# A graph network layer: own part written by ScalarE, range check on GpSimd and TensorE, output norm on ScalarE

## The diff under test

TensorE no longer adds the own part to a bank by three products with the identity: ScalarE keeps it in fp32 (`own`) and writes it into the bank (`seed`) before the gather of the next step. In the rich step two fp32 products replace six bf16 ones. The table's parts hold only the neighbours' half. The range check leaves ScalarE and VectorE: GpSimd compares with both bounds (`see_range`) and TensorE counts the misses with twelve one-column products. The output's norm goes from VectorE to ScalarE, with a shift that VectorE makes. GpSimd's residual parts and range passes come ahead of the power of their step. The rich weights come in a row ahead of the rich accumulations.

```diff
         def count_rich(G):
             nc.tensor.wait_ge(rich_done, G.n)
+            nc.tensor.wait_ge(seen_done, G.n)
+            for jb in range(NH):
+                cols = slice(jb * P, (jb + 1) * P)
+                for h in range(NH):
+                    nc.tensor.matmul(unfit_ps[:, jb:jb + 1], mask[:, G.par, h, cols], ones[:, 0:1], start=(h == 0), stop=False)
+                    nc.tensor.matmul(unfit_ps[:, jb:jb + 1], reached[:, 0, h, cols], minus_one[:, :], start=False, stop=False)
+                    nc.tensor.matmul(unfit_ps[:, jb:jb + 1], reached[:, 1, h, cols], ones[:, 0:1], start=False, stop=(h == NH - 1))
...
         def gather(G, T):
...
-            wait(pe, gelu_done, T.s - T.bank_back + 1)
             if T.levels is None:
+                wait(pe, gelu_done, T.s - T.bank_back + 1)
+                pe.wait_ge(sel32_done, G.n)
                 for h in range(NH):
-                    for part in range(3):
-                        pe.matmul(pre[T.bank][:, 0:T.kn, :], sel[:, G.par, h, :],
-                                  tab[:, G.par, part, h, O:2 * O].unsqueeze(1).to_broadcast([P, T.kn, O]),
-                                  start=(h == 0 and part == 0), stop=False, skip_group_check=True)
+                    pe.matmul(pre[T.bank][:, 0:T.kn, :], sel32[:, G.par, h, :], own[:, G.par, h, :].unsqueeze(1).to_broadcast([P, T.kn, O]),
+                              start=(h == 0), stop=False, skip_group_check=True)
             else:
-                for part in range(3):
-                    pe.matmul(pre[T.bank][:, :, :].rearrange("p (k h) o -> p k h o", h=NH), ident[:, :],
-                              tab[:, G.par, part, :, O:2 * O].unsqueeze(1).to_broadcast([P, 2, NH, O]),
-                              start=(part == 0), stop=False, skip_group_check=True)
+                pe.wait_ge(seed_done, (S - 1) * (G.n - 1) + T.bank + 1)
...
         def table_hi(G, s_free):
...
-            nc.scalar.copy(tab[:, G.par, 0], tab_ps[:, :, :]).then_inc(hi_done, 1)
+            nc.scalar.copy(own[:, G.par], tab_ps[:, :, O:2 * O]).then_inc(own_done, 1)
+            nc.scalar.copy(tab[:, G.par, 0], tab_ps[:, :, 0:O]).then_inc(hi_done, 1)
...
+        def seed(G, T):
+            nc.scalar.wait_ge(bits_set, 1)
+            nc.scalar.wait_ge(own_done, G.n)
+            wait(nc.scalar, gelu_done, T.s - T.bank_back + 1)
+            nc.scalar.copy(pre[T.bank][:, :, :].rearrange("p (k h) o -> p k h o", h=NH),
+                           own[:, G.par].unsqueeze(1).to_broadcast([P, 2, NH, O])).then_inc(seed_done, 1)
...
-        def see_range(G, side):
-            act = nc.scalar
...
-            ins = act.activation(signs[:, side], adj_sb[:, G.par], ACT.Sign, bias=below[:, side:side + 1], accum_out=seen[:, side:side + 1])
...
+        def out_norm(G):
+            act = nc.scalar
+            act.wait_ge(shift3_done, G.n)
+            for h in range(NH):
+                last = act.activation(y[:, G.par, h, :], y[:, G.par, h, :], ACT.Identity, bias=shift3[:, h:h + 1], scale=rstd3[:, h:h + 1])
+            last.then_inc(y_done, 1)
...
+        def see_range(G, side, at):
+            pool = nc.gpsimd
+            wait(pool, acc_done, at)
+            pool.wait_ge(adj_in[G.par], 16 * G.m)
+            wait(pool, richat_psd, G.n - 1)
+            pool.tensor_tensor(pool_carrier[:, side:side + 1], minus_half[:, 0:1], minus_half[:, 0:1], ALU.mult)
+            ins = pool.tensor_scalar(reached[:, side], adj_sb[:, G.par], (SMALLEST, LARGEST)[side], None, ALU.is_ge)
+            if side:
+                ins.then_inc(seen_done, 1)
...
         def pe_graph(g, c):
...
                 if i == 1 and there(g, c + 1):
+                    count_rich(graph(g, c + 1))
                     table_less(graph(g, c + 1), 0, hi_done, less_hi)
                 if i == 1 and there(g, c):
                     rich_rank_products(graph(g, c))
-                if i == 1 and there(g, c + 1):
-                    count_rich(graph(g, c + 1))
...
         def act_graph(g, c):
...
+                if i == 0 and there(g, c - 4):
+                    out_norm(graph(g, c - 4))
+                if i == 1 and there(g, c):
+                    copy_adj_r(graph(g, c))
+                if i == 3 and there(g, c + 1):
+                    copy_sel(graph(g, c + 1))
+                if there(g, c, i + 1) and i + 1 != S - 1:
+                    seed(*step(g, c, i + 1))
                 if there(g, c, i):
                     square(step(g, c, i)[1])
...
         def pool_graph(g, c):
             for i in range(S):
                 if i == 0 and there(g, c - 3):
-                    residual(graph(g, c - 3), 1, accs_before(g, c, i))
-                if i == 1 and there(g, c - 3):
-                    residual(graph(g, c - 3), 2, accs_before(g, c, i))
+                    residual(graph(g, c - 3), 2, accs_before(g, c, i + 1))
+                if i == 1 and there(g, c + 2):
+                    see_range(graph(g, c + 2), 0, accs_before(g, c, i + 1))
                 if i == 2 and there(g, c - 2):
-                    rstd_update(graph(g, c - 2))
+                    residual(graph(g, c - 2), 0, accs_before(g, c, i + 1))
+                if i == 2 and there(g, c + 2):
+                    see_range(graph(g, c + 2), 1, 0)
                 if i == 3 and there(g, c - 2):
-                    residual(graph(g, c - 2), 0, accs_before(g, c, i))
-                if i == 3 and there(g, c - 3):
-                    rstd_out(graph(g, c - 3))
+                    residual(graph(g, c - 2), 1, accs_before(g, c, i + 1))
                 if there(g, c, i):
                     rsqrt(step(g, c, i)[1])
+                if i == 1 and there(g, c - 2):
+                    rstd_update(graph(g, c - 2))
+                if i == 2 and there(g, c - 3):
+                    rstd_out(graph(g, c - 3))
...
         def dve_graph(g, c):
...
-                if i == 0 and there(g, c - 4):
-                    out_norm(graph(g, c - 4))
...
-                    check_range(graph(g, c + 1))
-                if i == 3:
-                    rich_part(g, c)
+                if i == 3 and there(g, c):
+                    rich_weights(graph(g, c), KTOT * (2 * g + c - 1))
...
-                if i < 3 and there(g, c, i - 4):
+                if there(g, c, i - 4):
                     G, T = step(g, c, i - 4)
                     for q in range(T.kn):
-                        acc_slot(G, T, q, G.n - 2)
+                        acc_slot(G, T, q, G.n - 1 if T.levels is None else G.n - 2)
+                        if i == 3 and q == 0 and there(g, c + 1):
+                            keep_weights(graph(g, c + 1), KTOT * (2 * g + c - 1) + (S - 1) * BASE_TILES)
+                        if i == 3 and q == 1 and there(g, c - 3):
+                            out_shift(graph(g, c - 3))
```

More of the change, by code:

```diff
@@ L86, in gnn_kernel @@
         upto_row = sb("upto_row", [P, N], bf16)
-        one_two = sb("one_two", [P, 2], bf16)
+        minus_one = sb("minus_one", [P, 1], bf16)
         order = sb("order", [P, NH, N])
@@ L126, in gnn_kernel @@
         rank_t = sb("rank_t", [P, 2, NH, N], bf16)
-        tab = sb("tab", [P, 2, 3, NH, 2 * O], bf16)
+        tab = sb("tab", [P, 2, 3, NH, O], bf16)
+        own = sb("own", [P, 2, NH, O])
         adj_n = sb("adj_n", [P, NH, N])
@@ L140, in gnn_kernel @@
         weight_i = sb("weight_i", [P, NH, 8], i32)
[L141 to L144, removed]
+        reached = sb("reached", [P, 2, NH, N], bf16)
         top = sb("top", [P, 2, NH, 2, EXTRACTED])
@@ L149, in gnn_kernel @@
         agg_t = sb("agg_t", [P, NH, P])
-        over = sb("over", [P, 3 * NH + 2])
+        over = sb("over", [P, 4 * NH])
         least = sb("least", [P, 2])
-        limit = sb("limit", [P, 3 * NH + 2])
+        limit = sb("limit", [P, 4 * NH])
         rich = sb("rich", [P, NH, 2], bf16)
@@ L158, in gnn_kernel @@
         sel = sb("sel", [P, 2, NH, P], bf16)
-        sel32 = sb("sel32", [P, NH, P])
+        sel32 = sb("sel32", [P, 2, NH, P])
         sel_t = sb("sel_t", [P, 2, NH, P])
@@ L186, in gnn_kernel @@
         rstd3 = sb("rstd3", [P, NH])
+        shift3 = sb("shift3", [P, NH])
         y = sb("y", [P, 2, NH, O])
         carrier = sb("carrier", [P, 6])
-        over_by = sb("over_by", [P, 3 * NH + 2])
+        pool_carrier = sb("pool_carrier", [P, 2])
+        over_by = sb("over_by", [P, 4 * NH])
         over1 = sb("over1", [P, 1])
@@ L207, in gnn_kernel @@
         sel_ps = small_ps[:, N:N + P].bitcast(bf16).rearrange("p (h j) -> p h j", h=NH)
-        counts_ps = small_ps[:, N + P:N + P + 3 * NH]
-        degrees_ps = small_ps[:, N + P:N + P + 6 * NH].rearrange("p (a s) -> p a s", a=2)
-        twice_ps = degrees_ps[:, 1, 0:NH]
+        counts_ps = small_ps[:, N + P:N + P + 4 * NH]
+        unfit_ps = counts_ps[:, 3 * NH:4 * NH]
         upto_ps = counts_ps[:, NH:3 * NH].rearrange("p (h a) -> p h a", h=NH)
@@ L229, in gnn_kernel @@
         tab_psd = sem("tab_psd")
+        own_done = sem("own_done")
```

(125 more changed lines are left out.)

## What the kernel has to compute

```python
# x: (32, 256, 128), adj: (32, 256, 256), sparse, diagonal set
m_j = einsum('bnd,do->bno', x, W1[:D])              # a neighbour's part
m_i = einsum('bnd,do->bno', x, W1[D:])              # a node's own part
pre = m_j[:, None, :, :] + m_i[:, :, None, :] + b1
msg = gelu(layernorm(pre, g1, be1))                 # for every pair (i, j)
agg = einsum('bijo,bij->bio', msg, adj)
updated = layernorm(concat([x, agg]) @ W2 + b2, g2, be2)
out = layernorm(x + updated)                        # no scale, no shift
```

## The kernel as it stood

| | before |
|---|---|
| median of 3 runs | 557.58 us (557.53 to 558.4) |
| profiled execution, own time | 557.71 us |
| its span in the profile | 555.9 us |
| TensorE matmul busy | 490.0 us (88%) |
| VectorE busy | 495.1 us (89%) |
| ScalarE busy | 475.4 us (86%) |
| GpSimd busy | 255.9 us (46%) |
| gelu L579, mean of one | 577 ns, x128 |
| range pass L609, mean of one | 731 ns, x64 |
| table copies L563, mean of one | 576 ns, x64 |
| VectorE's range instructions L798, L800, L788, mean of one between 200 and 300 us | 216, 155, 160 ns |

### One profiled run, no edit

One profiled execution on the slowest core, in us unless ns is written; L12 is line 12 of the kernel. 1 busy time (PEld: TensorE's weight loads), 2 busy tenths in 40 slices (PEclk: granted clock), 3 DMA queues, 4 the chain that ended last, 5 costly groups with the idle time before them and its releaser, 6 DMA issues. The chain is left out here.

```text
span 555.9 us, 19126 instructions
## 1 busy us (share of the span) xinstructions
PE 490.0 (88%) x5284; PEld 389.5 (70%) x5284; DVE 495.1 (89%) x2150; ACT 475.4 (86%) x1986; POOL 255.9 (46%) x320
## 2 busy tenths in 40 slices
PE   0389999999999999999999999999999999999950
PEld 0167777777877777777877777778777777777740
DVE  1548999999999999999999999999999999999972
ACT  0279999999999999999999999999999999999841
POOL 3012255454555454544454554544545545445553
PEclk9989999999999999999999999999999999999975
DMA  4011011121111211122111112212112112211110
GB/s 104 0 49 48 22 50 32 58 58 57 57 55 30 56 38 47 57 57 57 57 40 45 55 30 57 57 57 57 55 30 57 32 53 57 57 48 30 31 29 22
DMA packets 36764, 26.16 MB, mean 47 GB/s; under 512 B 2688, under 2 KB 36736, under 8 KB 36736
## 3 DMA queue, kind: packets, MB, share of 16 engines
q1 hardware_dynamic: 36736, 25.83, 16.6%
HBM read 21.63 MB, written 4.19 MB: 46 GB/s over the span
## 5 line engine op out<-in xcount | busy, mean ns | idle before, releaser
L656 POOL TENSOR_TENSOR rstd<-var,minus_half 128x4 f32<-128x4 f32 (+1 forms) x128 | 136.4, 1066 | 249.8 <-ACT var L573 246.6
L456 PEld LDWEIGHTS pre<-tab,onehot 128*128 128x128 bf16 x2880 | 171.8, 98 | 27.1 <-issue 0.6
L456 PE MATMUL pre<-tab,onehot 128*128 128x128 bf16 x2880 | 181.9, 219 | 0.0
L569 ACT ACTIVATE squares<-pre 128x128 bf16<-128x128 f32 x480 | 127.3, 290 | 20.3 <-PE pre L456 20.2
L851 DVE SCALAR_TENSOR_TENSOR pre<-pre,rstd,g1o 128x128 f32<-128x128 f32 x480 | 135.1, 347 | 0.0
L569 ACT ACTIVATION_READ_ACCUMULATOR squares<-pre 128x1 f32 x480 | 106.5, 222 | 0.0
L875 DVE SCALAR_TENSOR_TENSOR agg<-msg,wgt,agg 128x128 f32<-128x128 f32 x320 | 91.7, 343 | 0.0
L446 PE MATMUL pre<-tab,ident 128*128 128x512 bf16 x288 | 78.6, 382 | 1.7 <-ACT msg L579 1.7
L579 ACT ACTIVATE msg<-pre 128x512 f32<-128x512 f32 (+1 forms) x128 | 73.9, 577 | 0.3 <-PE pre L464 0.3
L464 PE MATMUL pre<-bias_rows,ones 128*128 128x512 bf16 (+1 forms) x128 | 46.9, 367 | 1.3 <-DVE pre L851 0.9
L609 ACT ACTIVATE signs<-adj_sb,below 128x512 bf16<-128x512 f32 x64 | 46.8, 731 | 0.0
(11 more groups left out here) (163 smaller groups left out, 1069.7 us busy)
## 6 DMA issues: line engine op xcount, KB each, us to landing
adj_sb<-in_adj SPq DMA_DIRECT2D x32, 256.0 KB, 2.8
xt_sb<-in_xt SPq DMA_DIRECT2D x32, 128.0 KB, 2.3
xt_late<-in_xt SPq DMA_DIRECT2D x32, 128.0 KB, 2.1
x_sb<-in_x SPq DMA_DIRECT2D x32, 128.0 KB, 2.3
out<-y SPq DMA_DIRECT2D x32, 128.0 KB, 2.6
w<-in_L_gnn_W SPq DMA_DIRECT2D x2, 128.0 KB, 2.3
bias<-in_L_gnn_b SPq DMA_DIRECT2D x2, 64.0 KB, 3.7
bias<-in_L_gnn_be SPq DMA_DIRECT2D x1, 64.0 KB, 4.5
```

The lines of the kernel that those rows point to most:

```text
L456: last = pe.matmul(pre[T.bank][:, q, :], pick, tab[:, G.par, part, jb, 0:O], start=False, stop=(jb == NH - 1 and part == 2), skip_group_ch ...
L569: last = nc.scalar.activation(squares[:, T.buf, q, :], pre[T.bank][:, q, :], ACT.Square, accum_out=ssq[:, T.buf, q:q + 1])
L656: pool.tensor_tensor(rstd[:, T.buf, 0:kn], var1[:, T.buf, 0:kn], minus_half[:, 0:kn], ALU.pow).then_inc(rstd_done, 1)
```

## Expected

No engine alone bounded the loop before; ScalarE would after, at 15.0 + 0.3 = 15.3 us. With waits, 15.55 us per graph against 16.0 saves 13.5 us over some 30 graphs: 544 us, range 533 to 559.

## Measured

The kernel needs nearly the same time, 0.48% less.

The changed kernel takes 555.19 us (552.69 to 555.93, six runs) against 557.56 us before in the same comparison: a ratio of 0.9952, 95% interval 0.993 to 0.9975. It is 0.5% faster, by 2.4 us where 13.5 were forecast. The profiled execution took 555.25 us, its span is 553.5 us.

The account below looks back on a forecast made before the run.

Parts of the forecast that it names:

- TensorE and VectorE lose about 1 us of work per graph: Steady loop, per graph: TensorE net some 1.1 us less work, VectorE about 1.0 us less.
- ScalarE becomes the bound: Steady loop: ScalarE's work does not fall, so it bounds the loop, at about 15.3 us per graph.
- ScalarE's work grows by 0.2 to 0.4 us to about 15.3 us: ScalarE per graph: seeds and norms added, range passes and table-copy time saved; net 0.2 to 0.4 us more.
- Its waits shrink from 1.0 to about 0.3 us: ScalarE's idle time per graph falls from 1.0 to about 0.3 us, giving 15.55 us per graph against 16.0.
- GpSimd has half its time free: In the steady loop before the change, GpSimd was taken to have half its time free.
- The rival, GpSimd's passes stretching VectorE's work: Strongest way to end slower: stretched SBUF-only work and a gelu-gather link, 0.3 us more per graph, 567 us; slower 0.13.
- 0.45 us per graph over some 30 graphs, 13.5 us: Whole run: 15.55 us per graph against 16.0, over some 30 graphs, saves 13.5 us, 544 us in all.

## Afterwards

### Why the prediction had the direction right and the gain wrong

The main cause of the small gain: the output's norm, moved to ScalarE, has to wait there for a chain through GpSimd and VectorE, 0.44 us per graph, on the engine that has become the fullest. With the power at the end of GpSimd's part of that chain moved ahead in GpSimd's list, and nothing else changed, the kernel took 536.68 us instead of 555.19, and the wait was gone.

That the time went down at all is luck as far as the forecast goes: it reasoned on the steady loop, one graph after another in the middle of the run, and there the period, the time from one graph to the next, was 15.76 us before and after.

- *TensorE and VectorE lose about 1 us of work per graph.* Right for TensorE, with 4.4 us less busy in 64 us, which is 1.1 us per graph. VectorE lost 3.3 us, 0.8 per graph, a little less than the 1.0 forecast. VectorE's wait for TensorE's count products, 0.6 us per graph before, went.
- *ScalarE becomes the bound.* Right: with the wait gone, one copy more on it, 0.60 us in its own row, raised the time by 16.3 us, 0.52 us per graph.
- *ScalarE's work grows by 0.2 to 0.4 us to about 15.3 us.* The number is nearly right, and by luck. By the busy time and the period of 15.76 us it grew by 0.43 us, from 14.74 to 15.17 (59.85 and 61.60 us of 64). But the forecast's own terms, three seeds (the copies that write the own part into the banks) of 0.58 us and a norm pair of 0.65 against two range passes of 0.73 and 0.2 to 0.4 for the table copies, add up to 0.5 to 0.7 us and not to 0.2 to 0.4. With that, and its period of 16.0 us before, it would have promised 0.2 us per graph or nothing. Two terms were sized too small as well: the seed takes 615 ns, and the norm pair 0.88 us. Queued instructions overlap, so the means overstate what they add: from start to start, in the changed kernel, the seed at 261.95 us took 0.52 us and the norm pair at 265.74 us 0.78. The base was rough: 64 us hold 4.06 graphs, so the period before was 15.76 us, not 16.0.
- *Its waits shrink from 1.0 to about 0.3 us.* This is the step that failed. They went from 1.02 to 0.59 us. The wait for TensorE's gather did go, but a new one of 0.44 us came in, so ScalarE's waits lost 0.43 us where its work gained 0.43 us, and the period stayed where it was. The wait could be read from the diff: the norm stands early in ScalarE's list, its shift needs GpSimd's power, and that power stands behind a residual part, a range pass and another power. The residual part is released by ScalarE's update norm, which stands only one step (5.08 us) ahead of the output's norm in ScalarE's own list.
- *GpSimd has half its time free.* True as a share, but it says nothing of a chain. A range pass takes 1.52 us, and the four instructions ahead of the output's power took 3.4 us together. With the passes cut to an eighth of their columns, and the order left as it was, the time was 538.41 us: a shorter chain cures the wait as well as an earlier power does. The Trainium skill, "GPSIMD Engine Reference", section Engine selection, has one-input elementwise add, multiply or max on GpSimd at roughly line rate; the comparison with a constant here took 1.52 us for 512 columns and 0.40 us for 64, about 2.5 ns a column, and VectorE's comparison of the same 512 columns with zero took 0.42 us, so for a comparison the measurement decides: it is much slower.
- *The rival, GpSimd's passes stretching VectorE's work.* It happens but was not the cause. With the passes cut, VectorE was busy 59.31 of 64 us instead of 61.25 in the kernel with the power ahead, and the time was no better (538.41 against 536.68 us), as VectorE was not the bound. The Trainium skill, "SBUF — State Buffer", section Who interferes with whom, says that GpSimd shares a port pair with VectorE, and that where an instruction of VectorE uses it, one blocks the other for a whole instruction. The trace agrees in part: a pair of one-hots that began 0.77 us into a range pass of 1.52 took 0.89 us, and 0.48 without a pass. It was held up, but for less than the rest of the pass, which would have made it about 1.2 us.
- *0.45 us per graph over some 30 graphs, 13.5 us.* In the loop the gain was nothing. The 2.4 us come from the fill of the pipeline, 2.8 us by the seventh graph's load: there no output is yet normed, and the graphs came every 14.5 to 14.7 us. The forecast of 544 us was too high for the kernel without the wait (536.68 us) and too low for the one with it.

Putting the output's norm back on VectorE, all else as changed, gave 528.87 us: ScalarE's busy time per graph falls from 15.17 to 14.51 us and its wait goes, and VectorE takes the norm in time it had free (it is then busy 63.42 of 64 us).

### What to carry to other kernels

When work moves to another engine, cost two things on it: the time of the work, and whether its input is ready at its place in that engine's list; follow the producers' lists back to the instruction that releases them. A wait has a price only on the engine that bounds the loop: here VectorE's 1.0 us per graph was free (with the range passes cut it stayed, and the time fell to 538.41 us all the same), while the kernel gained 18.5 us when ScalarE's 0.44 us went. A wait on that engine also costs the overlap of the instruction behind it with the one ahead, here some 0.1 us per graph. Measure the period in the middle of the run apart from fill and drain, since a gain of the whole run may hold none of the loop.

### What the runs showed of the hardware

GpSimd's comparison of 512 fp32 columns with a constant, written as bf16, took 1.52 us, where its multiply-add of 512 int32 columns into fp32 took 0.62 us at the start of the kernel before. Two powers of -0.5 per row took 0.7 us and four of them 1.0 us or more, so such small operations are long links in a chain. ScalarE's norm from SBUF with both a scale and a shift per row took 485 ns for 128 columns, where the update's norm from PSUM with a scale alone took 385.
